# First cross-attention loop: score products and key passes issued in turn

## What was changed

A new function, `score_with_key`, issues the four score products and the six passes of the key product alternately: score, key pass, score, key pass, score, key pass, score, and then the last three key passes behind a fourth. It is called where a step has a key product ahead and no turn between; the other steps keep their two blocks. The waits stand ahead of the first score and the first key pass as they did, and `score_mm` is signalled by the fourth score.

```diff
+        def key_pass(u, t, m):
+
+            pair, hf = (u % 2) * HALF + t % HALF, t // HALF
+            k, (w, z) = m // 3, (((wk_hi, zT[0]), (wk_hi, zT[1]), (wk_lo, zT[0])))[m % 3]
+            return nc.tensor.matmul(keys_ps[t % 2], w[:, k, pair * P:(pair + 1) * P], z[:, k, hf * HS:(hf + 1) * HS],
+                                    start=m == 0, stop=m == 3 * KT - 1)
+
+        def score_with_key(u, t, key):
+
+            n, key_n = u * ST + t, key[0] * ST + key[1]
+            if t == 0:
+                pe.wait_ge(key_ready, (u + 1) * ST)
+                pe.wait_ge(qblk_ready, u + 1)
+            if n >= 2:
+                pe.wait_ge(p_split, n - 1)
+            for m in range(3 * KT):
+                if m < HALF:
+                    last = nc.tensor.matmul(score_ps[t % 2][:, m * P:(m + 1) * P], keys[u % 2][:, m, t * P:(t + 1) * P],
+                                            qblk[u % 2][:, m].rearrange("p a n -> p (a n)"), start=True, stop=True)
+                if m == HALF - 1:
+                    last.then_inc(score_mm, 1)
+                if m == 0:
+                    if key[1] % HALF == 0:
+                        pe.wait_ge(zT_ready, 2 * KT * (key[0] // 2) + KT * (key[1] // HALF + 1))
+                    pe.wait_ge(key_read, key_n - 1)
+                last = key_pass(*key, m)
+            last.then_inc(key_mm, 1)
...
                 n = u * ST + t
                 lead = key_ahead(u, t) is None
-                if not (lead and key_ahead(*divmod(n - 1, ST)) is None):
+                group = turn_group(u, t)
+                turned_between = group and t < ST - 1
+                if key_ahead(u, t) and not turned_between:
+                    score_with_key(u, t, key_ahead(u, t))
+                elif not (lead and key_ahead(*divmod(n - 1, ST)) is None):
                     score(u, t)
                 if lead and n + 1 < UNITS * ST:
                     score(*divmod(n + 1, ST))
-                group = turn_group(u, t)
-                if group and t < ST - 1:
+                if turned_between:
                     turn_context(*group)
-                if key_ahead(u, t):
+                if key_ahead(u, t) and turned_between:
                     project_key(*key_ahead(u, t))
```

## What the kernel has to compute

```python
def _L0_xattn_ref(latents, context, cos, sin, ln_lat_g, ..., Wq, Wkv, Wo, bo):
    lat = layer_norm(latents, ln_lat_g, ln_lat_b)
    ctx = layer_norm(context, ln_ctx_g, ln_ctx_b)
    q = (lat @ Wq).reshape(b, n, HEADS, DHEAD).transpose(0, 2, 1, 3)
    kv = ctx @ Wkv
    k, v = jnp.split(kv, 2, axis=-1)
    ...
    k = apply_rope(k, cos[None, None], sin[None, None])
    attn = jnp.einsum('bhnd,bhsd->bhns', q, k) * DHEAD ** (-0.5)
    attn = jax.nn.softmax(jnp.clip(attn, -11.0, 11.0), axis=-1)
    out = jnp.einsum('bhns,bhsd->bhnd', attn, v)
    ...
    return out @ Wo + bo
...
x = x + _L0_xattn_ref(_layernorm(x, axis=-1), ctx_1024, ...)
x = x + _L0_attn_ref(...)      # then L0_ffn, L1_xattn, L1_attn, L1_ffn
```

## The kernel as it stood

| | before |
|---|---|
| median of 3 runs, us | 776.53 (772.54 to 777.19) |
| the profiled execution's own time, us | 777.01 |
| its span on the slowest core, us | 775.3 (cores: 767.7 to 775.3) |
| TensorE (PE) busy | 733.5 us, 95% |
| VectorE (DVE) busy | 549.0 us, 71% |
| ScalarE (ACT) busy | 409.0 us, 53% |
| GpSimd (POOL) busy | 227.4 us, 29% |
| granted TensorE clock, mean of each core | 0.987 to 0.994 |

### Its profile

One profiled execution on the slowest core, in us unless ns is written; L12 is line 12 of the kernel. 1 busy time (PEld: TensorE's weight loads), 2 busy tenths in 40 slices (PEclk: granted clock), 3 DMA queues, 4 the chain that ended last, 5 costly groups with the idle time before them and its releaser, 6 DMA issues.

```text
span 775.3 us, 11745 instructions; the slowest of 8 cores (767.7 to 775.3 us)
## 1 busy us (share of the span) xinstructions
PE 733.5 (95%) x4274; PEld 579.2 (75%) x4274; DVE 549.0 (71%) x1079; ACT 409.0 (53%) x721; POOL 227.4 (29%) x255
## 2 busy tenths in 40 slices
PE   1998999999999999999999999999999999998797
PEld 0566888888888888888888888887767365776644
DVE  5488899889969979987988996776566443334423
ACT  3556566766756776665677585675312332320331
POOL 2553253343334334333433432435400100001000
PEclk9999999999999999999999999999999799999999
DMA  8410010010020020001002000000299992889710
GB/s 237 154 55 0 1 56 8 9 55 8 5 59 7 1 62 8 1 8 55 8 2 62 8 0 8 3 6 8 49 290 300 282 321 69 278 270 307 257 36 4
DMA packets 56105, 65.10 MB, mean 84 GB/s; under 512 B 14744, under 2 KB 47976, under 8 KB 56048
## 3 DMA queue, kind: packets, MB, share of 16 engines
q1 hardware_dynamic: 56048, 64.36, 27.4%
HBM read 64.22 MB, written 0.10 MB: 83 GB/s over the span
## 4 chain that ended last, share of the span: by engine, by line
PE 75%; DVE 12%; issue 7%; ACT 2%; DMA 2%; POOL 1%; SPq 0%; POOLq 0%; DVEq 0%; ACTq 0%
PE ps L209 13%; PE ps L793 12%; PE ps L211 12%; PE ps L210 12%; PE ps L1572 4%; PE ps L1595 3%; DVE kcos L593 2%; PE ps L770 2%; PE ps L837 2%; PE ps L847 2%; DVE ksin L595 2%; DVE room L576 2%; PE ps L763 2%; DMA keys<-in_wk_pairs 2%; DVE p_lo L612 2%
## 5 line engine op out<-in xcount | busy, mean ns | idle before, releaser
L434 POOL TENSOR_TENSOR keys<-kcos,ksin 128x512 f32<-128x512 f32 x128 | 164.2, 1283 | 302.2 <-DVE ksin L595 302.2
L505 ACT ACTIVATE p_hi<-clipped 128x512 fp32r<-128x512 f32 x128 | 81.2, 634 | 166.1 <-DVE clipped L604 166.1
L793 PEld LDWEIGHTS ps<-qblk,keys 128*128 128x128 f32 x1024 | 133.2, 192 | 14.4 <-POOL keys L434 2.7
L793 PE MATMUL ps<-qblk,keys 128*128 128x128 f32 x1024 | 136.5, 276 | 1.9 <-POOL keys L434 1.9
L604 DVE TENSOR_SCALAR clipped<-ps 128x512 f32<-128x512 f32 x128 | 87.6, 684 | 46.5 <-PE ps L793 46.0
L209 PE MATMUL ps<-zT_hi,wk_hi 128*128 128x512 f32 x256 | 112.1, 438 | 0.3 <-DVE kcos L593 0.2
L209 PE MATMUL ps<-p_hi,z_hi 128*128 128x512 f32 x256 | 102.0, 398 | 4.8 <-DVE p_lo L612 2.7
L211 PE MATMUL ps<-zT_hi,wk_lo 128*128 128x512 f32 x256 | 100.4, 392 | 0.0
L211 PE MATMUL ps<-p_hi,z_lo 128*128 128x512 f32 x256 | 100.4, 392 | 0.0
L210 PE MATMUL ps<-zT_lo,wk_hi 128*128 128x512 f32 x256 | 100.3, 392 | 0.0
L210 PE MATMUL ps<-p_lo,z_hi 128*128 128x512 f32 x256 | 100.1, 391 | 0.0
(11 more groups left out here) (319 smaller groups left out, 963.0 us busy)
## 6 DMA issues: line engine op xcount, KB each, us to landing
columns<-in_ctx_T SPq DMA_DIRECT2D x8, 1024.0 KB, 8.7
context<-in_ctx SPq DMA_DIRECT2D x8, 1024.0 KB, 11.6
e_up<-in_L_ffn_W SPq DMA_DIRECT2D x8, 1024.0 KB, 16.3
e_down<-in_L_ffn_W SPq DMA_DIRECT2D x8, 1024.0 KB, 15.1
room<-in_ctx SPq DMA_DIRECT2D x7, 1024.0 KB, 6.1
e_up<-in_L_ffn_w SPq DMA_DIRECT2D x8, 512.0 KB, 11.6
e_down<-in_L_ffn_w SPq DMA_DIRECT2D x8, 512.0 KB, 12.9
spiral_w<-in_L_attn_w SPq DMA_DIRECT2D x2, 1024.0 KB, 9.7
```

What stands on the lines that cost most here:

```text
L434: nc.gpsimd.tensor_tensor(out=keys[u % 2][:, t % HALF, (t // HALF) * HS:(t // HALF + 1) * HS], in0=kcos[t % 2][:], in1=ksin[t % 2][:], op= ...
L505: nc.scalar.activation(p_hi[n % NH][:], clipped[n % 2][:], ACT.Exp, scale=DH ** -0.5)
L793: last = nc.tensor.matmul(score_ps[t % 2][:, j * P:(j + 1) * P], keys[u % 2][:, j, t * P:(t + 1) * P], qblk[u % 2][:, j].rearrange("p a n ...
```

## Measured

The kernel now needs 1.5% more time.

| | before | after |
|---|---|---|
| median of 4 runs, us | 774.85 | 786.72 |
| the profiled execution's own time, us | 777.01 | 785.2 |
| its span on the slowest core, us | 775.3 | 783.5 |
| loop, from the first pass of the first weighing to the first pass of the last (the 128th), median of 8 cores, us | 493.5 | 504.1 |

The ratio is 1.0148, 95% interval 1.0114 to 1.0181, and the medians are 11.9 us apart. The loop alone, read from the timelines of all eight cores, is 10.6 us longer, which lies within the interval of the whole (8.8 to 14.0 us).

What follows compares the result with a forecast made beforehand. The prediction took TensorE, busy nearly without a gap, to bound the first cross-attention's loop. With a direct effect of about zero, 776.5 us plus 2.5 us of stalls gave 779 us, range 765 to 797 us.

Steps and rivals of the forecast that it cites:

- No gain from hiding weight loads: Scores in 97 steps of the first cross-attention loop: stream-bound at 0.111 us each, loads already hidden, so direct effect about zero.
- Nothing lost in the stream: TensorE's change from scores to key passes: the first key pass ends on usual spacing, so a switch costs next to nothing.
- The stall behind the copy of the mix: Weighing at 15 unit starts waits for ScalarE's copy, slack 0.37 us: 0.1 to 0.3 us each, 1.5 to 4.5 us.
- The slide of the copy: Scores end 0.69 us later; clip, exponentials and split, with the copy behind the exponentials, slide some 0.4 us in light steps.
- the check of slacks: Consumers of the later scores: the split's slack of 1.96 us holds, the mix copy's 0.37 us gives some stall.
- Weight loads running ahead: Rival in 97 steps: score pairs behind long passes save 0.3 us each, 29 us, about 748 us; faster by over 1%: 0.18.
- A cost of 0.1 us for each switch: Rival: three more switches back to key passes per step, 0.1 us each, give 805 us; slower by over 1%: 0.25.

## Review

### Why the range held and the sum fell short

The main cause of the loss is that the alternation ends the scores 0.69 us later in a step and begins the key passes 0.67 us earlier, while the loop has little slack for either: TensorE stalls in 6 steps for a PSUM bank of the key products (4.1 us) and at the second steps of 14 units for ScalarE's copy of the mix (4.1 us, and 0.8 us in the step behind it), and the stream itself costs another 1.2 us; with 0.3 us in the remaining steps that makes 10.5 us, where the loop is 10.6 us longer and the kernel 11.9 us (774.85 to 786.72 us).

**No gain from hiding weight loads: right.** The prediction held that a score product is bound by its stream, its weight load already lying beside the instruction ahead, so that spreading the scores gains nothing. The alternating scores took 0.11 us each, as in the blocks. The Trainium skill, "TensorE: Matmul & The Clock Gate", section "LDWEIGHTS (loading the stationary operand)", puts a load of 128 columns at 128/1.2 = 107 ns; by that a load just fits beside a score instruction of 0.111 us. The trace agrees in so far as nothing was gained where a score's neighbour was a pass of 0.23 us; its own records of the weight loads last 0.19 us each and overlap, so they do not show the length of a load by itself.

**Nothing lost in the stream: nearly right.** It said a switch costs next to nothing. In 67 steps without a stall, full alternation cost 0.018 us a step, 1.2 us in all. One score, three passes, three scores and three passes cost 0.028 us a step, so the price does not follow the number of switches; what it does follow stays open.

**The stall behind the copy of the mix: right in kind, its slack misread.** The prediction had ScalarE's copy end 0.37 us ahead of the weighing pass that needs it and put 0.1 to 0.3 us on each of 15 unit starts, 1.5 to 4.5 us in all, with 2.5 us in its sum. It measured 4.1 us: 0.32 to 0.38 us at ten starts, 0.16 to 0.17 us at four, nothing at the last; and 0.8 us more in the steps behind. The 0.37 us were read at one start and taken for all. A pass starts 0.14 to 0.15 us behind the copy at the soonest, so the slack there was 0.22 us, and it was so in units 3, 7 and 11 alone. It was nothing in units 1, 2, 6 and 10, of which the last three lost 0.73 us to this copy in the kernel before already, some 0.05 us in units 4, 8 and 12, and 0.5 us in units 5, 9, 13 and 14. The slide of the copy, put at 0.4 us, differed too. In units 5, 9, 13 and 14 VectorE had stood idle for the scores of step 0 in the kernel before, so clip, exponentials and copy slid by the whole 0.7 us. In the others it was busy until behind the end of the scores, and the copy slid by less, 0.55 us in units 3, 7 and 11 and 0.33 to 0.39 us in the rest. A slide of 0.4 us against a distance of 0.37 us gives 0.03 us a start, 0.45 us in 15; the 0.1 to 0.3 us that the prediction used do not follow from them, so that the measured total lies in 1.5 to 4.5 us is partly luck. The stall needs no alternation: with the old order and only the signal of the scores given 0.69 us later the loop was 7.2 us longer, 5.8 us of it here. With the scores delayed by one pass (0.23 us) in place of three, it went.

**The key passes: missed.** The failed step is the check of slacks: it looked at the split and at the copy of the mix, the consumers of a later score, and not at the key passes, which the change starts before the other scores. In step 5 of six units `kcos`, the product of VectorE that frees the bank for the next key product, ended 0.71 us ahead of the pass; it came 0.61 us later and its pass 0.67 us earlier, and TensorE stood for some 0.6 us, 4.1 us in the six. The prediction has no term for it. Three runs bear it out. With the scores delayed by one pass the stall was 0.20 us. With the score signal late but the key passes at their old place it was 0.07 us. With VectorE's statistics of the context read from 64 columns in place of 256, which takes away work just ahead, it was 0.02 us.

**The strongest rivals: both fell.** Weight loads running ahead (748 us) showed nowhere. A cost of 0.1 us for each switch (805 us) is five times as much for one switch as full alternation cost for a whole step. The kernel did become slower, as this rival has it, but by waits and not by switches.

**The range.** 765 to 797 us holds 786.72; the likeliest time, 779 us, was 7.7 us low. That the range held is owed to its width: a stall of 4.1 us that nobody had looked for fits in it. The sum had 2.5 us for the loop, which measured 10.5: 4.1 of the missing 8.0 are the key bank stall, 2.4 the term of the copy (4.9 in place of 2.5) and 1.5 the stream with the remaining steps. The likeliest class, within 1%, did not come; slower by over 1%, given 0.25, did.

Where the delay counts was misjudged once more, in an experiment. Putting back the two blocks in step 0 of all units and step 2 of the odd ones returned 2.1 us of 10.6, because VectorE, given time in step 2, idled 0.40 us for the late scores of step 3. Of the variants run, only the one with step 0 of all units and every step of the odd units back in blocks was at the time of before (ratio 1.0005, 0.9992 to 1.0017).

### What to carry to other kernels

Reordering inside a block that the busiest engine runs without a gap removes nothing by itself, but it moves every signal and every wait in it: list for each buffer where its producer now ends and where its consumer now begins, and take the slack at every place where the wait occurs, not at one or in a usual step: the same copy had between 0 and 0.5 us of it. Two moves towards each other add up. Here a producer 0.61 us later and a consumer 0.67 us earlier used up a distance of 0.71 us, where the late scores alone, with the key passes at their old place, cost 0.07 us a step. The early key passes alone were not run; by the distance of 0.71 us they would cost next to nothing. An experiment that moves only the signal, with the stream as it was, tells such a loss from a cost of the stream in one run.

### What the runs showed of the hardware

Plain f32 products of 128 columns and split-precision passes of 512 columns can alternate on TensorE at almost no cost: 0.018 us a step for four changes to the passes in place of one. Passes of 512 columns followed each other at 0.227 to 0.231 us at a granted clock of 1.00, in blocks and alternating. The Trainium skill, "TensorE: Matmul & The Clock Gate", section "Back-to-back issue gap", has about 131 ns for a sustained stream of 512 columns and about 216 ns for an isolated gap; these passes ran close to the second figure and never near the first, and here the measurement decides.
